# Mixture of experts: dense over all tokens, or routed through gathered tiles of rows

## What was changed

The experts no longer see all rows. A new flow "route" makes a one-hot of the indices and has TensorE multiply it by a matrix of 1/128 and by a strictly triangular one, which gives the counts per expert and each pair's rank; VectorE turns them into a slot for each of the 1,024 pairs, in tiles of 128 rows that belong to one expert each, and into the expert of each of 15 tiles. The rows of the first sequence are turned into row form, scattered to memory by 8 indirect DMAs, read back by 2 plain ones and turned again. The weights of each tile (512 KB) are gathered by an indirect DMA from one table, 15 in all, into 11 buffers. Each tile takes four matmuls of 128 columns for w1 and four for w2. VectorE copies each w1 product out of PSUM, and ScalarE applies gelu to four tiles at once in place. The results are stored by 4 DMAs, and 8 indirect DMAs gather them by slot; VectorE weights and adds them. All these DMAs are issued by GpSimd. The ORDER strings of all four engines are new; only GpSimd's is shown. The scratch for descriptors that GpSimd makes (`dynamic_dma_scratch_size`) goes from 1,024 to 2,048 bytes.

```diff
+TILES = N * TOPK // P + E - 1
+PUTS = NT * TOPK
+TG = 4
+TILE_GROUPS = -(-TILES // TG)
+W_SETS = 11
...
-        "ew1": h["L1_ffn_w1"],
-        "ew2": np.stack([by_rows(v) for v in h["L1_ffn_w2"]]),
+        "experts": np.concatenate([h["L1_ffn_w1"], np.stack([by_rows(v) for v in h["L1_ffn_w2"]])], 2).reshape(E * P, 2 * FF),
+        "route": np.concatenate([np.triu(np.ones((P, P)), 1), np.tile(np.arange(16), (P, 1)), np.arange(P)[:, None]], 1),
...
+def route_steps():
+    return [("hot",), ("rank",), ("slots",), ("tiles",)]
+
+
+def in_group(g):
+    return range(TG * g, min(TG * g + TG, TILES))
+
+
 def expert_steps():
-    s = [("route",)]
-    for pair in range(E // 2):
-        both = (2 * pair, 2 * pair + 1)
-        s += [("h", e, j) for e in both for j in range(JF)] + [("gelu", pair)] + [("t", e, t) for e in both for t in range(NT)]
-    return s + [("turn",), ("s1",), ("s2",), ("s3",)]
+    s = [("rows",)] + [("put", c) for c in range(PUTS)] + [("get", i) for i in range(TG - 1)] + [("fetch",)]
+    s += [("get", i) for i in range(TG - 1, W_SETS)]
+    for g in range(TILE_GROUPS):
+        s += [("tx", g)] + [("h", i) for i in in_group(g)] + [("gelu", g)]
+        if g:
+            s += [("y", g - 1)]
+        if g == 1:
+            s += [("get", i) for i in range(W_SETS, TILES)]
+    return s + [("y", TILE_GROUPS - 1)] + [("take", c) for c in range(PUTS)] + [("sum",), ("turn",), ("s1",), ("s2",), ("s3",)]
...
+        "x": lane(("route", 0), ("expert", 0), ("finish0", 0)),
...
-    "pool": ("upup2up2up2usp2usp2ups2usup2upusp2up2usp2u2supupupus2up2u6vs26v"),
+    "pool": ("upup2up2up2usp2usp2ups2usp3upusp2up2usp2u2supup2usp2u6xp2x2u4xvxv2xv3xv2xs2x2v2x4vx8vxv2x2v3x2v5x9v"),
...
+        hsh = vrow[:, NT - 1, 512:512 + N]
...
+        xs_store = nc.dram_tensor("xs_store", [TILES * P, D], F32, kind="Internal").ap()
+        ys_store = nc.dram_tensor("ys_store", [TILES * P, D], F32, kind="Internal").ap()
...
+        half = lambda v, i: v[:, 2 * FF * i:2 * FF * i + 2 * FF]
+        w_sets = [gru_w[:], xn0_both[:], wqkv[:, 0, 0:2 * FF]] + [half(v, i) for v in flat for i in range(2)]
+        x_row = side[:, 5, :]
+        x_back = [network[:, 0, P * i:P * i + P] for i in range(12)] + [cent0[:, P * i:P * i + P] for i in range(TILES - 12)]
+        x_slots = x2s
+        eh = sc(0, 2 * TG * JF * P).rearrange("p (g i n) -> p g i n", g=2, i=TG)
+        y_rows = [sc(4096 + TG * P * g, TG * P) for g in range(TILE_GROUPS)]
+        yg = sc(6144, PUTS * D)
+        eacc = sc(4096, N)
         es = [sc(5120 + N * i, N) for i in range(4)]
...
-            load_experts(0)
+            load_routing()
+            sp.wait_ge(cleared, 1)
+            sp.dma_start(xs_store.rearrange("(p r) (a d) -> p (r a) d", p=P, d=WIN),
+                         kT[:, 0, 0:WIN].unsqueeze(1).broadcast_to([P, TILES * D // WIN, WIN])).then_inc(rows_cleared, 16)
...
-            load_routing()
-            for pair in range(1, E // 2):
-                load_experts(pair)
...
+            def route_does(b, s):
+                need(pe, route, "dve", 0, ("hot",), "h")
+                need(pe, setup, "dve", 0, ("bias", 1), "b")
+                mm(o_bank[:, 0:E * PUTS], mean, hot)
+                mm(o_bank[:, E * PUTS:2 * E * PUTS], lower, hot).then_inc(route.sem["pe"], 1)
+
...
+                at = place[s]
+                bank = expert_banks[at % 2]
+                if at >= 2:
+                    need(pe, expert, "dve", 0, uses[at - 2], "c")
+                elif at:
+                    need(pe, head[1], "dve", B - 1, ("wo", NT - 1), "x")
+                else:
+                    need(pe, qkv[1], "dve", B - 1, ("rot", NT - 1), "s1")
+                if kind == "rows":
+                    need(pe, post[1], "dve", 0, ("normed", "out"), "n")
+                    for t in range(NT):
+                        last = pe.transpose(bank[:, P * t:P * t + P], xn1[0][:, P * t:P * t + P], ident)
+                elif kind == "tx":
+                    if s[1] == 0:
+                        pe.wait_ge(rows_back, 32)
+                    for i in in_group(s[1]):
+                        last = pe.transpose(bank[:, P * (i % TG):P * (i % TG) + P], x_back[i], ident)
+                elif kind == "h":
+                    i = s[1]
+                    g = i // TG
+                    if i % TG == 0:
+                        need(pe, expert, "dve", 0, ("tx", g), "c")
+                    pe.wait_ge(experts_in[i % W_SETS], 16 * (i // W_SETS) + 16)
                     for j in range(JF):
-                        last = mm(expert_banks[e % 2][:, P * t:P * t + P], eh[:, e % 2, j, P * t:P * t + P], ew2[e][:, j, :],
-                                  start=(j == 0), stop=(j == JF - 1))
-                    last.then_inc(XE, 1)
-                else:
-                    pe.wait_ge(expert.sem["dve"], expert.count("dve", 0, ("t", E - 1, NT - 1), "a"))
+                        last = mm(bank[:, P * j:P * j + P], w_sets[i % W_SETS][:, P * j:P * j + P],
+                                  x_slots[g % 2][:, P * (i % TG):P * (i % TG) + P])
+                elif kind == "y":
+                    g = s[1]
+                    need(pe, expert, "act", 0, ("gelu", g), "g")
+                    for i in in_group(g):
+                        for j in range(JF):
+                            last = mm(bank[:, P * (i % TG):P * (i % TG) + P], eh[:, g % 2, i % TG, P * j:P * j + P],
+                                      w_sets[i % W_SETS][:, FF + P * j:FF + P * j + P], start=(j == 0), stop=(j == JF - 1))
+                else:
+                    need(pe, expert, "dve", 0, ("sum",), "a")
                     for t in range(NT):
-                        last = pe.transpose(bank_c[:, P * t:P * t + P], eacc[:, t, :], ident)
-                    last.then_inc(XE, 1)
-
-            run(pe, "pe", {"setup": setup_does, "mix": mix_does,
+                        last = pe.transpose(bank[:, P * t:P * t + P], eacc[:, P * t:P * t + P], ident)
+                last.then_inc(XE, 1)
...
                 if kind == "gelu":
-                    pair = s[1]
-                    if pair:
-                        need(act, expert, "pe", 0, ("t", 2 * pair - 1, NT - 1), "p")
-                    for k in range(2 * JF):
-                        e, j = 2 * pair + k // JF, k % JF
-                        need(act, expert, "pe", 0, ("h", e, j), "p")
-                        A(eh[:, e % 2, j, :], expert_banks[k % 2], ACT.Gelu).then_inc(XA, 1)
+                    g = s[1]
+                    need(act, expert, "dve", 0, ("h", in_group(g)[-1]), "c")
+                    flat_h = eh[:, g % 2, 0:len(in_group(g)), :].rearrange("p i n -> p (i n)")
+                    A(flat_h, flat_h, ACT.Gelu).then_inc(XA, 1)
                     act.preload_act_table_set(EXP_LN)
...
+                if kind == "hot":
+                    dve.wait_ge(routing_loaded, 48)
+                    V.tensor_copy(ehf, eidx).then_inc(RV, 1)
+                    after("hot", "i")
+                    V.tensor_tensor(hot, ehf.unsqueeze(1).broadcast_to([P, E, PUTS]), upto[:, 0:E].unsqueeze(2).broadcast_to([P, E, PUTS]),
+                                    ALU.is_equal).then_inc(RV, 1)
+                elif kind == "rank":
+                    need(dve, route, "pe", 0, s, "r")
+                    share = o_bank[:, 0:E * PUTS].rearrange("p (e c) -> p e c", e=E)
+                    V.tensor_reduce(many, share, X, ALU.add).then_inc(RV, 1)
+                    after("rank", "m")
+                    V.tensor_tensor(over, many.unsqueeze(2).broadcast_to([P, E, PUTS]), upto[:, 0:E].unsqueeze(1).broadcast_to([P, E, PUTS]),
+                                    ALU.is_gt).then_inc(RV, 1)
+                    after("rank", "g")
+                    V.tensor_reduce(tiles_of, over, X, ALU.add).then_inc(RV, 1)
...
+                    flat_tot = tot.rearrange("p e c -> p (e c)")
+                    V.tensor_tensor_scan(ends.rearrange("p e c -> p (e c)"), flat_tot, flat_tot, 0.0, ALU.add, ALU.bypass).then_inc(RV, 1)
+                elif kind == "slots":
+                    after("rank", "s")
+                    V.tensor_tensor(order, ends, tot, ALU.subtract).then_inc(RV, 1)
+                    after("slots", "x")
+                    ahead = o_bank[:, E * PUTS:2 * E * PUTS].rearrange("p (e c) -> p e c", e=E)
+                    V.scalar_tensor_tensor(order, order, float(P), ahead, ALU.mult, ALU.add).then_inc(RV, 1)
+                    after("slots", "r")
+                    V.tensor_tensor(order, order, hot, ALU.mult).then_inc(RV, 1)
+                    after("slots", "h")
+                    V.tensor_reduce(slotf, order.rearrange("p e c -> p c e"), X, ALU.add).then_inc(RV, 1)
+                    after("slots", "f")
+                    V.tensor_copy(slot, slotf).then_inc(RV, 1)
...
+                    V.tensor_tensor(upto_tile, upto[:, 0:TILES].unsqueeze(2).broadcast_to([P, TILES, E]),
```

(131 more changed lines are left out.)

93 lines of the change are left out of this document (32 added, 61 removed).

## The program it belongs to

```python
for each of two layers:
    xn = layernorm(x)
    x = x + mixer(xn) * silu(ffn(xn))
# layer 0: mixer = gated recurrence (a scan), ffn = two blocks of windowed attention with an MLP
# layer 1: mixer = global attention with 16 heads (softmax over the queries), ffn = the experts below

def _L1_ffn_ref(x, scores, expert_weights, expert_indices, w1, w2, bias):
    SL, BS, HS, FF, E, TOPK = (256, 2, 128, 512, 8, 2)
    ...
    order = jnp.argsort(flat_idx)
    tok = order // top_k
    tokens_per_expert = jnp.bincount(flat_idx, length=n_exp).astype(jnp.int32)
    xs = xf[tok]
    h = jax.nn.gelu(jax.lax.ragged_dot(xs, w1, tokens_per_expert), approximate=False)
    ys = jax.lax.ragged_dot(h, w2, tokens_per_expert)
    ys = ys * flat_w[order][:, None]
    out = jnp.zeros_like(xf).at[tok].add(ys)
    return out.reshape(sl, bs, hs) + bias
```

## The kernel as it stood

| | |
|---|---|
| median of 3 timed runs | 454.24 us (454.0 to 465.9) |
| time of the profiled execution | 454.62 us |
| its span, slowest core | 452.8 us (all cores 450.9 to 452.8) |
| mean granted TensorE clock, slowest core | 0.992 |
| PE / VectorE / ScalarE / GpSimd busy | 406.9 / 313.7 / 317.9 / 125.9 us |
| DMA, mean over the span | 55 GB/s, 24.84 MB |
| the chain that ended last, by engine | PE 56%, DVE 21%, ACT 12%, issue 5%, POOL 4%, DMA 1% |

### Profiler output for the unedited kernel

The page is one execution under the profiler, slowest core; times in us unless marked ns, Lnnn a source line. Parts: engine busy times, 40 slices in busy tenths (PEclk is TensorE's granted clock), DMA queues, the critical chain, the costliest instruction groups (busy, mean ns, idle before and its releaser), DMA issues.

```text
span 452.8 us, 7689 instructions; the slowest of 8 cores (450.9 to 452.8 us)
## 1 busy us (share of the span) xinstructions
PE 406.9 (90%) x2804; PEld 208.1 (46%) x2804; DVE 313.7 (69%) x649; ACT 317.9 (70%) x723; POOL 125.9 (28%) x120
## 2 busy tenths in 40 slices
PE   1789989978989888878899989999999999999996
PEld 1346556545545654324455525343554444323632
DVE  3787999986689987678785372789272627772763
ACT  2337777788359779366677778889777866897862
POOL 1355573632186540065720010131010201120110
PEclk9969999999999999999999999999999999999999
DMA  8910000000000000300037492111274201310101
GB/s 244 328 52 2 0 3 3 0 2 1 1 0 2 1 2 1 93 0 1 2 78 184 90 256 59 35 35 38 69 187 93 69 3 35 71 52 18 37 1 46
DMA packets 14902, 24.84 MB, mean 55 GB/s; under 512 B 1808, under 2 KB 7952, under 8 KB 14736
## 3 DMA queue, kind: packets, MB, share of 16 engines
q1 hardware_dynamic: 14864, 24.35, 19.7%
HBM read 17.53 MB, written 6.82 MB: 54 GB/s over the span
## 4 chain that ended last, share of the span: by engine, by line
PE 56%; DVE 21%; ACT 12%; issue 5%; POOL 4%; DMA 1%; DVEq 0%; ACTq 0%; POOLq 0%
PE pb L705 23%; PE o_bank L705 14%; PE pq L705 11%; PE s L705 4%; ACT ex L1203 2%; DVE stat L1430 2%; PE s L796 2%; DVE vsc L1406 2%; DVE scratch L1443 1%; PE pb L826 1%; DVE scratch L1397 1%; POOL scratch L1614 1%; ACT side L1063 1%; POOL side L1602 1%; DVE vsc L1409 1%
## 5 line engine op out<-in xcount | busy, mean ns | idle before, releaser
L1658 POOL TENSOR_TENSOR vsc<-vrow,rinv 128x256 f32<-128x256 f32 x32 | 20.0, 625 | 186.8 <-DVE rinv L1522 177.9
L1509 DVE TENSOR_REDUCE nmax<-pb 128x1 f32<-128x512 f32 x64 | 42.4, 680 | 11.9 <-PE pb L705 11.8
L1124 ACT ACTIVATE scratch<-pb,stat 128x128 f32<-128x128 f32 x128 | 36.7, 378 | 14.0 <-DVE stat L1430 14.0
L1509 DVE TENSOR_REDUCE nmax<-pq 128x1 f32<-128x512 f32 x32 | 21.8, 682 | 33.5 <-PE pq L705 33.4
L705 PE MATMUL pq<-wqkv,hsh 128*128 128x512 f32 x64 | 36.3, 668 | 4.4 <-DVE hsh L1387 2.6
L705 PEld LDWEIGHTS pb<-vb,scratch 128*64 128x64 f32 (+1 forms) x320 | 25.2, 148 | 19.9 <-issue 10.2
L705 PE MATMUL pb<-vb,scratch 128*64 128x65 f32 (+1 forms) x320 | 29.7, 237 | 3.5 <-DVE scratch L1443 2.3
L705 PE MATMUL o_bank<-ex,vsc 128*64 128x512 f32 x128 | 31.0, 605 | 0.0
L1624 POOL COPY vb<-va 128x512 f32<-128x512 f32 x12 | 7.3, 611 | 78.6 <-ACT va L1106 78.6
L1614 POOL TENSOR_TENSOR scratch<-scratch 128x1024 f32<-128x1024 f32 x11 | 25.9, 2352 | 9.2 <-DVE scratch L1401 9.1
L1509 DVE TENSOR_REDUCE nmax<-s 128x1 f32<-128x512 f32 x32 | 21.8, 682 | 8.5 <-PE s L705 8.2
(11 more groups left out here) (286 smaller groups left out, 1026.5 us busy)
## 6 DMA issues: line engine op xcount, KB each, us to landing
parts_store<-side SPq DMA_DIRECT2D x8, 384.0 KB, 3.9
qs<-parts_store SPq DMA_DIRECT2D x16, 192.0 KB, 3.5
ks<-parts_store SPq DMA_DIRECT2D x16, 192.0 KB, 3.6
parts_store<-side SPq DMA_DIRECT2D x8, 256.0 KB, 4.1
network<-in_network SPq DMA_DIRECT2D x2, 789.0 KB, 12.6
wqkv<-in_wqkv SPq DMA_DIRECT2D x2, 768.0 KB, 10.8
w_global<-in_global SPq DMA_DIRECT2D x1, 1280.0 KB, 17.8
parts_store<-side SPq DMA_DIRECT2D x8, 128.0 KB, 3.9
```

The lines of the kernel that those rows point to most:

```text
L1124: last = A(prob[u % 2][:, r, :], sims[:, P * r:P * r + P], ACT.Exp, bias=top[:, r:r + 1])
L1509: V.tensor_reduce(nmax[:, c % 8:c % 8 + 1], s_bank[c % 4], X, ALU.max, negate=True).then_inc(GV, 1)
L1658: G.tensor_tensor(vsc[:, w % 2].rearrange("p (m a) d -> p m a d", a=2), vrow[:, m:m + 2, 2 * V1 * p:2 * V1 * (p + 1)].rearrange("p m (a d) ...
```

## Timing with the edit

The edit hardly moved the run time (-0.38%).

| | before | after |
|---|---|---|
| median of 7 runs | 454.24 us (453.72 to 465.9) | 453.12 us (451.97 to 471.23) |
| span, slowest core | 452.8 us | 451.4 us |
| PE / VectorE / ScalarE / GpSimd busy | 406.9 / 313.7 / 317.9 / 125.9 us | 391.2 / 330.2 / 305.5 / 162.4 us |
| DMA | 24.84 MB | 32.58 MB |

The ratio is 0.9962, 95% interval 0.9952 to 0.9973: about 1.7 us gained, where 16 us were forecast. Disturbed executions, which most kernels here have, are left out of all ratios; two experiments had too few others and get none.

What follows compares the result with a forecast made beforehand. The prediction took TensorE to set the pace where the experts run. From 454 us it took 27 us of TensorE work and gave back about 11 us for other engines' costs: 454 - 27 + 11 = 438 us, range 427 to 458.

Steps and rivals of the forecast that it cites:

- 27 us off TensorE: Expert stage: TensorE's work falls from 56.5 us to 29 us, about 27 us less.
- nearly all of it on the path: Experts: nearly all of the about 27 us TensorE loses was said to lie on the path, though not all comes through.
- 11 us back: About 11 us returned for ScalarE limiting in places, VectorE's copies and routing operations, and GpSimd's DMA issues and waits.
- small routing operations: On VectorE: some 20 of them, counted with 24 PSUM copies against 28 accumulating adds given up.
- Four matmuls of 128 columns: Experts on TensorE: four w2 products of 128 columns took 0.89 us; 120 products at that price make 26.7 us.
- A copy out of PSUM: On VectorE: 24 copies at about 0.68 us, the price of its reduction of the same shape, 16 us.
- ScalarE does come level with TensorE: Global attention asks ScalarE for 114 us; with less TensorE work between, the exponentials become the limit in places.
- Indirect issues: On GpSimd: no row prices one, so 1 to 1.5 us each was taken as an assumption.
- the feared 3 us each: Rival on GpSimd: an indirect issue holds it 3 us or more, 31 of them over 90 us; slower 0.12.
- the 467 us: Rival's total: rotations and scalings behind indirect issues make TensorE wait, some 40 us against 27 saved; slower 0.12.

## Review

### Why the prediction was wrong, and where it was right

**The main cause.** The change does save what it was meant to save: from the first score product of the global attention to the core's end took 196.2 us before and 172.8 after, 23.4 less. But that product starts at 275.4 us instead of 255.4. The 20.0 us ahead of the experts eat the gain, and the kernel moved from 454.24 to 453.12 us. (These are medians over the cores, and they make 3.4 us; the time is the slowest core's, and the cores of the changed kernel differ by 7 us, so that 1.1 of it is left.)

**What the 20 us are.** The largest part is the order of the steps. All four engines got new ORDER strings, which also reshuffle the steps ahead of the experts, windowed attention and all. The dense kernel with that reshuffling and nothing else of the change took 465.18 us against 454.38, 10.8 more; its first score product came 10.6 us later, and what follows it took as long as ever, 195.8 us. From 225 to 255 us TensorE was busy for 28.2 us in the old order and 21.9 to 22.1 in three kernels with the new one, with and without scatters. In that dense kernel the delay opens behind 200 us: the fourteenth of the 16 adds by which GpSimd finishes the rotation of q and k in the windowed attention ran at 199.4 us (201.0 in the old order), the fifteenth, now behind two operations that close the first sequence, at 217.5 (209.1), and ahead of its last scaling GpSimd waited 19.93 us on core 0 for a copy of ScalarE, instead of 3.64. The second part is the routing work, around 62 us into the kernel. With it left out the kernel took 445.88 us against 453.12, and the first score product came 5.7 us earlier. The remaining 3.7 us (269.7 without routing against 266.0 in the dense kernel in the new order) are what is left for the scatters, the gathers and their traffic; they were not taken apart. The shares come from different kernels, and that they add up is taken for granted.

**The step that failed.** The forecast took 27 us off TensorE, called that "nearly all of it on the path", and gave 11 us back for ScalarE, copies, small routing operations and DMA issues, all of it as costs beside the experts. It counted the routing among VectorE's busy time, and gave the new order of the windowed attention no price at all. Both terms lie in front of the experts, and at the first score product they measured 10.6 and 5.7 us. The give-back beside the experts was oversized in turn: a net gain of 27 - 11 = 16 us was forecast there, and 23.4 came. Put together, 454.2 - 23.4 + 20.0 = 450.8 us for a middle core, against 453.12 measured on the slowest. That 453.12 lies inside the forecast's range of 427 to 458 us is luck: the two misses, ahead of the experts and beside them, partly cancel.

**Right.** TensorE's share: from the first score product to the end it was busy for 161.2 us on the slowest core instead of 188.8, 27.6 less, where 27 were forecast, and its idle time there grew from 7.5 to 12.9 us only. Four matmuls of 128 columns cost TensorE 0.89 us for a w1 product too, as taken from the w2 products. A copy out of PSUM takes 0.680 us, as taken from the reduction of the same shape. ScalarE does come level with TensorE: from 380 to 410 us it is busy for 28.03 of 30 us and TensorE for 27.00, where they had 27.24 and 29.91. Indirect issues were assumed at 1 to 1.5 us; the scatters take 1.00 us each and 0.30 between them, the gathers of results 0.97. So the feared 3 us each didn't come, nor the 467 us. But its mechanism, an in-order GpSimd queue in which rotations stand behind scatters, is there: the first scatter waited 8.04 us for its rows and the last rotation add ran at 245.86 us instead of 224.21. It isn't the sole lever: with the scatters moved back in GpSimd's order alone, the rotation ran at 229.76 us on core 0, and GpSimd then waited 16.53 us for ScalarE, so that the last scaling came at 249.27, 1 us earlier than in the changed kernel (250.24); that kernel took 463.44 us at best.

**Why the gain can't simply be had back by the old order.** With the old order on all engines and the scatters at the end, the kernel took 456.72 us. Scatters, the read-back and the first weight gathers then run while the stacks of q and k are stored and loaded: on core 0 the last store took 10.55 us to land instead of 4.2, and the first score product came at 273.6. With the first weight gathers held back it landed in 5.2 us, and the fastest of that kernel's four runs took 453.64 us. Holding them back cost 6.8 us of waiting for weights on a core where the routing work was left out as well; that kernel took 446.69 us, no better than the 445.88 of the new order with routing left out. Between these two the first score product is 10 us earlier in the old order (259.7 against 269.7), and what follows takes 7.6 us more (180.4 against 172.8). So the price of the order is shown in the dense kernel, and at the first score product of the routed one; that the routed kernel would be faster by it is not shown. Which engine's string or which pair of steps leaves the hole from 225 to 255 us was not tried, GpSimd's scatters apart; the place to look is the end of the windowed attention, from 200 us on.

### What to carry to other kernels

A change that shortens one stage and re-draws the order of all of them has two prices; run the new order on the old kernel to learn the second, which here took 10.8 of 23.4 us. Small serial work, here 18 operations of VectorE, most of which take about 0.2 us, is priced by where it stands in a full engine's queue, and by what it waits for there, and not by its busy time: left out, it gave back 7.2 us. And pick one milestone that splits the kernel at the change, read it on every core, and compare both halves: an unchanged total can be two large differences.

### What the runs showed of the hardware that was not expected

**A conversion of 128x8 elements took 3.25 us.** VectorE and GpSimd on core 2 of after (timelines):

```profile
62.24 0.60 DVE L1628 TENSOR_TENSOR ex<-ex 128x64 f32<-128x64 f32 x1
...
63.18 3.25 DVE L1632 CAST kept<-ex 128x8 int32<-128x8 f32 x1
```
```profile
62.15 0.61 POOL L1732 COPY vb<-va 128x512 f32<-128x512 f32 x1 [2.72 <-ACT va L1161]
...
63.28 1.89 POOL L1738 TENSOR_TENSOR scratch<-scratch,vsc 128x1024 f32<-128x1024 f32 x1
65.14 1.27 POOL L1714 TENSOR_TENSOR side<-side,sq 128x512 f32<-128x512 f32 x1
```

The conversion ends at 66.43 us, GpSimd's second product at 66.41, so VectorE stood until GpSimd was done with two more operations in a row; the operation at 62.24 ends at 62.84, just behind GpSimd's copy (62.76). A multiply and maximum with two inputs in its place took 3.25 us as well. Neither the conversion nor the integer output costs this by itself. With GpSimd idle another conversion of the same size and an operation that writes more integers took 0.16 and 0.23 us, on the same core:

```profile
40.02 0.16 DVE L1600 CAST ex<-ex 128x8 f32<-128x8 int32 x1
```
```profile
111.45 0.23 DVE L1641 TENSOR_SCALAR kept<-ex 128x15 int32<-128x15 f32 x1
```

The Trainium skill, "SBUF — State Buffer", section "SBUF: two separate sides", states that VectorE and GpSimd share a port pair under an exclusive lock: it goes, for a whole instruction, to whichever starts first, an operation of GpSimd or one of VectorE in a two-port mode or with two inputs from SBUF (these only against an operation of GpSimd that reads SBUF), and the other fully blocks. These rows agree with it, and show besides that VectorE was not let in between GpSimd's operations.

**TensorE's clock after a wait.** Behind those rows TensorE stood idle, on core 2 of after:

```profile
65.31 0.63 PE L833 MATMUL s<-const,scratch 128*128 128x128 f32 x4 [0.89 <-POOL scratch L1738]
69.05 0.34 PE L740 MATMUL pb<-vb,scratch 128*64 128x65 f32 x1 [3.11 <-issue]
...
72.89 2.07 PE L740 MATMUL pq<-wqkv,vrow 128*128 128x512 f32 x2
...
77.77 1.02 PE L740 MATMUL s<-wqkv,vrow 128*128 128x512 f32 x2
```

A pair of matmuls of 512 columns takes 2.07 us at 72.89 and 1.02 at 77.77. The granted clock was 0.50 from 72 to 76 us, which is 1.2 GHz; it was 0.83 over the window from 60 to 90 us, and 1.00 there with the routing left out. So an idle stretch of 3.1 us was followed by a stretch at 1.2 GHz, and part of the routing's 7.2 us is likely this; it was not measured apart.

**Stores slow down beside other DMAs.** The last store of the q and k stacks landed 4.2 us after the start of its issue before, and 10.55 us after it with three weight gathers of 512 KB and the read-back of the rows in flight (core 0, old order, scatters last). With the gathers held back it took 5.2 us there; in the new order, with the gathers held back too, it took 6.4 to 8.6 us on cores 0 to 3, so the gathers are not all of it. The Trainium skill, "DMA: Bandwidth & Descriptors", section "Issuing engines are not separate DMA queues", says that DMAs of all issuing engines run on the same 16 DMA engines and interleave; these landings agree.

**A second plain DMA on GpSimd** waited 7.20 us with nothing visible behind one that moved 1,536 rows (issued at 258.32 us on core 2 of after; the second went out at 266.64).

**Engines stop for 3 to 5 us during the scatters, without a visible cause,** in the kernels with the scatters at the end: VectorE on one core 5.1 us with the routing work and 4.4 and 3.1 us on one without, not on every core. Whether the scatters' writes or something else stop them was not isolated.
